# A new opening for an 8-core two-layer gated-attention kernel: chunks centred on TensorE, chunk 0 ahead, z and v in a bank each

## Chip, cores and metric

The kernel runs on all 8 cores of one Trainium2 chip, as one program. The metric is the time on the device in microseconds (us), that of the slowest core. Each core has its own engines: TensorE (PE, with its weight loads PEld), VectorE (DVE), ScalarE (ACT), GpSimd (POOL) and SyncE (SP), which here only issues DMAs.

## What is computed

The input x is (4, 32, 128, 64): batch, channels, T, Q. Two layers of the same kind follow each other, "intra" along Q and "inter" along T. The reference, cut to one layer:

```python
u = (x - mu) / sqrt(var + EPS) * g + b        # norm over the 32 channels
f = _unfold(u)                                # windows of 2 positions: tokens of 64 features
q = f @ Wq * Dk ** -0.5; k = f @ Wk; v = f @ Wv
gk = log_sigmoid(f @ Wg1 @ Wg2) / 32.0
# in chunks of 32 tokens, 4 heads of 32: cumulated gates, masked scores, a state carried on
o = gated_linear_attention(q, k, gk, v)
o = o / sqrt(mean(o * o, -1) + EPS) * gn
g = (o * silu(f @ Wr)) @ Wo
y = _deconv1d(g, ct_w, ct_b) + x              # transposed convolution and residual
```

## The kernel before, in words

Each core has one batch entry and half of Q. Partitions hold 4 groups of 32 channels. The engines' streams are written by hand, one function for each engine inside `build`, in the order in which the engine is to run them; semaphores are the only link between them. Every engine runs its list strictly in order, so the place of a call in the list matters as much as what it waits for.

**Opening.** x comes in four chunks of 128 x 520 (`load_x`, SP). For each chunk c: `mean_x` (PE, L957) multiplies by a block matrix of 1/32 (`ones32`, filled by DVE, L801 to L804), `center` (DVE, L652) subtracts, `square_x` (ACT, L387) squares, `var_x` (PE, L960) averages the squares, `log_x` and `exp_x` (ACT, together `rstd_x`) make the reciprocal root, `norm_x` (DVE, L659) scales, `split_hi` (ACT, L407) and `split_lo` (DVE, L669) write the result as two f16 parts U0. Tokens F for group 0 are made from U0 by copies on the engines (`copy_hi` on ACT, `copy_lo` on DVE, two for each part and chunk), for the other groups by DMAs (`load_group`, SP). The weights of layer 0 are issued by ACT, those of layer 1 by GpSimd (`load_weights`). `multiply_gate` (PE) multiplies Wg1 by Wg2, `copy_gate_weight` (DVE) copies it, `weights_hi` and `weights_lo` (DVE, L619 to L631) split all weights into f16 parts, `multiply_head`/`prepare_head` do the same for the output weights, `prepare_norm` scales gamma and beta (gb), `prepare_sums` casts the matrix tri.

**Main work.** Layer 0 has 8 groups g of two halves each (kh = 0 to 15), layer 1 has 8 groups of one half each (kh = 16 to 23). For each half: `project_gv` (PE, L971) makes the gate input z and v side by side, 4 tiles of tokens times 2 products (f16 high and low part) of 256 columns, into pGV; `gate_exp` (ACT, L421), `cap_gate` (DVE, L675), `gate_log` (ACT, L432), `max_gate` (DVE, L682) turn z into the gate, `copy_v` (ACT, L427) takes v, `split_gate_hi` (DVE) and `split_gate_lo` (GpSimd, for half 0 and half 16 DVE) split the gate, `sum_gate` (PE, L1014) cumulates it into pC, `decays` (ACT, L438) makes eq and ek, `project_qk` (PE) and `decay_q`/`decay_k` (DVE) make QI and ki. Then scores, mask, attention, the factors, and the heads `head0`, `head1`. pGV is one tensor over two banks, tiles x (z, v) x 128, so either bank holds z and v of two tiles. The next `project_gv` waits for `max_gate` of the half before (L982). The loops at L524, L840 and L1166 hold the steady order of layer 0; chunks 2 and 3 of x go through inside or just before them.

The lines that matter below: the PE opening L1143 to L1165, the ACT opening L503 to L523, the DVE opening L801 to L839, SP L309 to L320, GpSimd L341 to L364. Before the change PE starts like this:

```python
for c in range(2):
    pe.wait_ge(x_in[c], DMA)
    mean_x(c)
var_x(0)
multiply_gate(0, pC)
var_x(1)
```

## Time and profile before

| what | us |
|---|---|
| median of 3 runs | 201.97 (201.08 to 204.04) |
| the profiled execution's own time | 200.6 |
| span of its slowest core (core 6) | 198.8 |
| spans of the 8 cores | 194.1 to 198.8 |
| PE busy in the span | 169.0 (85%) |
| DVE busy | 159.3 (80%) |
| ACT busy | 134.7 (68%) |
| GpSimd busy | 50.8 (26%) |

The profile records one execution, every instruction with start and duration, for each core. The span runs from the first to the last instruction of a core. In a timeline, an instruction that had to wait has in brackets how long its engine was idle before it and what released it. Busy shares are means over stages with different limits, so they don't say what an edit of the opening is worth.

### The profile page before, as it was taken

How to read it: one execution, taken by the hardware profiler on the slowest of the kernel's cores; microseconds unless marked ns; L12 is line 12 of the kernel's file. 1: busy time of each engine (PE TensorE's matmuls, PEld its weight loads, DVE VectorE, ACT ScalarE, POOL GpSimd, SP SyncE). 2: the span in 40 equal slices, each digit the busy share in tenths (PEclk: the TensorE clock that was granted, in tenths of full speed). 3: DMA queues.
4: the chain of work that ended last, by engine and by line, in shares of the span. 5: the costliest groups of instructions: out<-in, count | busy, mean ns of one | idle time of the engine just before them, and what ended most of it. 6: DMA issues, size and time to landing. Idle time of an engine off the chain costs nothing.

```text
span 198.8 us, 5541 instructions; the slowest of 8 cores (194.1 to 198.8 us)
## 1 busy us (share of the span) xinstructions
PE 169.0 (85%) x2116; PEld 115.6 (58%) x2116; DVE 159.3 (80%) x272; ACT 134.7 (68%) x257; POOL 50.8 (26%) x49
## 2 busy tenths in 40 slices
PE   2796588798898999999999788889799999999941
PEld 2463365576676666665566367666566666664611
DVE  3748956899898989898987664578888988987995
ACT  2259558796979797879465846646669769766760
POOL 8400022222242424242402100020222422421330
PEclk9999979999999999999999969999999999999995
DMA  6800214531414141411110001100010010000101
GB/s 128 251 22 14 38 32 78 109 107 31 77 27 75 33 71 38 74 38 31 30 29 1 3 8 23 48 20 23 7 26 18 13 30 0 3 2 3 53 16 40
DMA packets 21594, 8.32 MB, mean 42 GB/s; under 512 B 17280, under 2 KB 20448, under 8 KB 21568
## 3 DMA queue, kind: packets, MB, share of 16 engines
q1 hardware_dynamic: 20976, 7.27, 16.2%
...
q10 hardware_dynamic: 416, 0.35, 0.7%
...
q14 instruction: 9, 0.07, 0.1%
HBM read 2.52 MB, written 0.52 MB: 15 GB/s over the span
## 4 chain that ended last, share of the span: by engine, by line
PE 46%; DVE 25%; issue 15%; ACT 10%; DMA 1%; DVEq 1%; ACTq 0%
PE pAO L1069 8%; PE pAO L1085 4%; ACT gln L436 4%; DVE AT L730 3%; PE pAO L1102 3%; DVE ki L722 3%; DVE gcap L680 3%; PE pGV L986 3%; DVE Z L791 2%; PE pQK L992 2%; PE pAO L1119 2%; PE pGV L987 2%; PE pQK L993 2%; PE pAO L1039 2%; PE pC L1025 2%
## 5 line engine op out<-in xcount | busy, mean ns | idle before, releaser
L352 POOL TENSOR_TENSOR gate_lo<-gate,gate_hi 128x512 f16<-128x512 f32 x22 | 26.4, 1198 | 106.5 <-DVE gate_hi L694 106.5
L986 PE MATMUL pGV<-Whi,F 128*128 128x256 f16 x96 | 23.2, 280 | 5.9 <-DVE gate L687 3.1
L360 POOL TENSOR_TENSOR og<-o_r,fac 128x512 f32<-128x512 f32 x14 | 18.4, 1313 | 34.6 <-issue 17.6
L687 DVE SCALAR_TENSOR_TENSOR gate<-pGV,gln 128x512 f32<-128x512 f32 x24 | 16.6, 691 | 11.8 <-ACT gln L436 11.3
L987 PE MATMUL pGV<-Wlo,F 128*128 128x256 f16 x96 | 23.1, 280 | 0.0
L736 DVE TENSOR_TENSOR AT<-pAO,CONST 128x1024 f32<-128x1024 f32 x16 | 19.5, 1217 | 0.5 <-PE pAO L1069 0.5
L730 DVE TENSOR_TENSOR AT<-pAO,CONST 128x1024 f32<-128x1024 f32 x16 | 19.5, 1216 | 0.5 <-PE pAO L1039 0.3
L425 ACT ACTIVATE gexp<-pGV 128x512 f32<-128x512 f32 x24 | 14.4, 598 | 7.5 <-PE pGV L987 7.5
L1069 PEld LDWEIGHTS pAO<-QI,ki 32*128 32x128 f32 x256 | 15.5, 186 | 6.6 <-issue 5.4
L436 ACT ACTIVATE gln<-gcap 128x512 f32<-128x512 f32 x24 | 15.2, 633 | 5.9 <-DVE gcap L680 5.8
L1069 PE MATMUL pAO<-QI,ki 32*128 32x128 f32 x256 | 18.6, 283 | 0.2 <-issue 0.2
L1039 PE MATMUL pAO<-Qbd,ki 128*64 128x128 f32 x256 | 17.5, 279 | 1.1 <-ACT xln L395 1.1
L1025 PE MATMUL pC<-tri,gate_hi 128*128 128x128 f16 x96 | 13.7, 222 | 4.0 <-issue 3.6
L993 PE MATMUL pQK<-F,Wlo 128*128 128x512 f16 (+1 forms) x48 | 17.0, 354 | 0.0
L992 PE MATMUL pQK<-F,Whi 128*128 128x512 f16 (+1 forms) x48 | 16.4, 356 | 0.5 <-DVE ki L722 0.5
L481 ACT ACTIVATE osq<-pAO 128x512 f32<-128x512 f32 x16 | 9.7, 605 | 10.3 <-PE pAO L1085 10.2
L1039 PEld LDWEIGHTS pAO<-Qbd,ki 128*64 128x64 f32 x256 | 13.6, 136 | 5.1 <-issue 2.5
L722 DVE TENSOR_TENSOR ki<-pQK,ek 128x512 f32<-128x512 f32 x24 | 16.4, 683 | 0.1
L986 PEld LDWEIGHTS pGV<-Whi,F 128*128 128x128 f16 x96 | 9.6, 100 | 11.4 <-issue 8.8
L448 ACT ACTIVATE eq<-pC 128x256 f32<-128x256 f32 (+1 forms) x24 | 10.7, 445 | 8.0 <-PE pC L1026 7.9
L715 DVE TENSOR_TENSOR QI<-pQK,eq 128x256 f32<-128x256 f32 (+1 forms) x24 | 12.2, 509 | 4.2 <-ACT eq L448 3.9
L1102 PE MATMUL pAO<-osq,ones 128*128 128x512 f32 x22 | 11.6, 609 | 3.6 <-DVE o_r L751 3.6
...
## 6 DMA issues: line engine op xcount, KB each, us to landing
Qbd<-QI SPq DMA_DIRECT2D x64, 32.0 KB, 1.9
...
F<-U1hi SPq DMA_DIRECT2D x14, 32.0 KB, 1.9
F<-U1lo SPq DMA_DIRECT2D x14, 32.0 KB, 1.9
...
```

What stands on the lines that cost most here:

```text
L352: nc.gpsimd.tensor_tensor(gate_lo[kh % 2][:], gate[kh % 2][:], gate_hi[kh % 2][:], ALU.subtract).then_inc(gate_lo_ready, 1)
L360: nc.gpsimd.tensor_tensor(og[:, g % PG, :], o_r[g % 2][:], fac[:], ALU.mult).then_inc(og_ready, 1)
L436: nc.scalar.activation(gln[kh % 2][:], gcap[kh % 2][:], ACT.Ln, bias=1.0).then_inc(gln_ready, 1)
L722: nc.vector.tensor_tensor(ki[kh % NK][:], pK, ek[kh % 2][:], ALU.mult).then_inc(ki_ready, 1)
L730: nc.vector.tensor_tensor(to[:].rearrange("p (a w q) -> p a w q", w=2, q=OWN), pA[:, x, :].rearrange("p (a q) -> p a q", q=OWN).unsqueeze( ...
L736: nc.vector.tensor_tensor(to[:].rearrange("p (a t) -> p a t", t=P), pA.rearrange("p x (j t) -> p (x j) t", t=P), mask1.unsqueeze(1).broadc ...
L986: nc.tensor.matmul(o, tok, Whi[n][:, 0:2, :].rearrange("p a n -> p (a n)"), start=True, stop=False)
L987: last = nc.tensor.matmul(o, tok, Wlo[n][:, 0:2, :].rearrange("p a n -> p (a n)"), start=False, stop=True)
L992: nc.tensor.matmul(to, Whi[n][:, m, :], moving, start=True, stop=False)
L993: return nc.tensor.matmul(to, Wlo[n][:, m, :], moving, start=False, stop=True)
L1039: a = nc.tensor.matmul(pA[w * WIN:(w + 1) * WIN, x, j * H * OWN:(j + 1) * H * OWN], ki[kh % NK][:, line * WIN:(line + 1) * WIN], Qbd[g % 2 ...
L1069: a = nc.tensor.matmul(pA[:, i, t], ki[kh % NK][r, t], QI[g % 2][r, t], start=True, stop=True)
```

## The change

- `center_x(c)` on PE: chunks 0 and 1 are multiplied by CEN, a block matrix I - 1/32, straight into PSUM (pXC); there is no mean and no subtraction for them. ACT squares them from PSUM and DVE's norm reads them from PSUM. CEN is an input of its own and is the first DMA of ACT; cols is now issued after the large weights.
- PE starts with 3 products without use (`keep_clock(WARM, pC)`), then `center_x(0)`, `multiply_gate(0)`, `center_x(1)`, `var_x(0)`, `var_x(1)`, 6 more products without use. The gate weight and the heads of layer 1 stand behind `project_gv(1)`, ahead of `sum_gate(0)`.
- Chunk 0 goes through alone: ACT and DVE bring it to F and do the exp of gate 0 before chunk 1's exp, norm and split. For half 1 DVE makes all four copies. Group 1 is loaded half by half (`load_half`).
- Squares of chunks 2 and 3 go from ACT to GpSimd. GpSimd fills Qbd first and issues layer 1's weights only once layer 0's large ones have landed. `load_x(2)` goes ahead of CONST.
- z and v: each has a bank of pGV; `project_gv` makes z with 8 products of 128 columns, then v with 8. The exp waits for z alone, `copy_v` for v; the next v waits for `copy_v`. pC moves to the fourth bank of pAO.
- `weights_hi(1)` and `weights_lo(1)` go to the end of step g = 1, x = 0 of layer 0; `center(3)` goes ahead of `cap_gate(3)`; `mean_x(3)` ahead of `sum_gate(2)`; `var_x(2)` behind `sum_gate(1)`; `copy_v` later in ACT's opening.

```diff
+WARM = 3
...
+def centring():
+
+    return np.kron(np.eye(PG), np.eye(C) - 1.0 / C).astype(np.float32)
...
-        pGV = ctx.enter_context(nc.psum_tensor("pGV", [P, TILES, 2, P], F32))
-        pC = ctx.enter_context(nc.psum_tensor("pC", [P, S], F32))
+        pGV = ctx.enter_context(nc.psum_tensor("pGV", [P, 2, TILES, P], F32))
...
-        pX = [pA, pQK, pA, pAO[:, 1:3], pGV0, pQ, pGV0, pO]
+        pX = [pQK, pQK, pA, pAO[:, 1:3], pGV0, pQ, pGV0, pO]
+        pXC = [pA, pAO[:, 2:4]]
...
# SP
             load_x(0)
             load_x(1)
+            load_x(2)
             sp.dma_start(CONST[:, :], const).then_inc(const_in, DMA)
-            load_x(2)
             load_x(3)
-            load_group(1)
+            load_half(0, sp)
+            load_half(1, sp)
...
# GpSimd
-            load_weights(1, pool)
             for m in range(2):
                 nc.gpsimd.memset(Qbd[m][:], 0.0).then_inc(q_zeroed, 1)
+            pool.wait_ge(w_in[0]["proj"], DMA)
+            load_weights(1, pool)
...
+            square_x(2)
...
             for kh in range(1, 3):
                 split_gate_lo(kh)
+            square_x(3)
...
# ACT
+            act.dma_start(CEN[:, :], cen).then_inc(cen_in, DMA)
             load_weights(0, act)
...
             act.wait_ge(zeroed, 3)
             square_x(0)
+            rstd_x(0)
             square_x(1)
-            rstd_x(0)
-            rstd_x(1)
-            for c in range(2):
-                split_hi(c)
-                copy_hi(c)
+            split_hi(0)
+            copy_hi(0)
+            log_x(1)
             gate_exp(0)
+            exp_x(1)
+            split_hi(1)
+            gate_log(0)
             copy_v(0)
-            gate_log(0)
             gate_exp(1)
-            copy_v(1)
             gate_log(1)
             decays(0)
-            square_x(2)
+            copy_v(1)
             gate_exp(2)
-            copy_v(2)
             gate_log(2)
             decays(1)
+            copy_v(2)
             rstd_x(2)
...
# DVE
+            copy_gate_weight(0, pGV1)
             prepare_norm(0)
-            center(0)
-            center(1)
-            copy_gate_weight(0, pC)
             weights_hi(0)
+            norm_x(0)
             weights_lo(0)
-            norm_x(0)
+            split_lo(0)
+            copy_lo(0)
             norm_x(1)
-            for c in range(2):
-                split_lo(c)
-                copy_lo(c)
-            prepare_norm(1)
-            for n in range(2):
-                prepare_head(n, pHead[n])
-            copy_gate_weight(1, pO)
             cap_gate(0)
-            prepare_sums(0)
-            weights_hi(1)
+            split_lo(1)
             max_gate(0)
+            copy_lo(1)
             split_gate_hi(0)
             split_gate_lo(0)
+            prepare_sums(0)
+            cap_gate(1)
             center(2)
-            prepare_sums(1)
-            cap_gate(1)
-            weights_lo(1)
             max_gate(1)
             decay_q(0)
             split_gate_hi(1)
             decay_k(0)
             cap_gate(2)
+            copy_gate_weight(1, pO)
+            for n in range(2):
+                prepare_head(n, pHead[n])
+            prepare_norm(1)
             max_gate(2)
...
                     if g == 1 and x == 0:
                         split_lo(3)
+                        weights_hi(1)
+                        weights_lo(1)
...
# PE
+            def center_x(c):
+                for i in range(2):
+                    last = nc.tensor.matmul(pXC[c][:, i, 0:LNW[c] // 2], CEN[:], x_chunk(c)[:, i, :], start=True, stop=True)
+                last.then_inc(cx_done, 1)
...
                 for j in range(TILES):
-                    o = pGV[:, j, :, :].rearrange("p a n -> p (a n)")
                     tok = tokens(kh)[:, j * P:(j + 1) * P]
-                    nc.tensor.matmul(o, tok, Whi[n][:, 0:2, :].rearrange("p a n -> p (a n)"), start=True, stop=False)
-                    last = nc.tensor.matmul(o, tok, Wlo[n][:, 0:2, :].rearrange("p a n -> p (a n)"), start=False, stop=True)
-                last.then_inc(gv_done, 1)
+                    nc.tensor.matmul(pGV[:, 0, j], tok, Whi[n][:, 0, :], start=True, stop=False)
+                    last = nc.tensor.matmul(pGV[:, 0, j], tok, Wlo[n][:, 0, :], start=False, stop=True)
+                last.then_inc(z_done, 1)
+                if kh > 0:
+                    pe.wait_ge(v_ready, kh)
+                for j in range(TILES):
+                    tok = tokens(kh)[:, j * P:(j + 1) * P]
+                    nc.tensor.matmul(pGV[:, 1, j], tok, Whi[n][:, 1, :], start=True, stop=False)
+                    last = nc.tensor.matmul(pGV[:, 1, j], tok, Wlo[n][:, 1, :], start=False, stop=True)
+                last.then_inc(v_done, 1)
...
-            for c in range(2):
-                pe.wait_ge(x_in[c], DMA)
-                mean_x(c)
+            keep_clock(WARM, pC)
+            pe.wait_ge(cen_in, DMA)
+            pe.wait_ge(x_in[0], DMA)
+            center_x(0)
+            multiply_gate(0, pGV1)
+            pe.wait_ge(x_in[1], DMA)
+            center_x(1)
             var_x(0)
-            multiply_gate(0, pC)
+            pe.wait_ge(xln_ready, 1)
             var_x(1)
-            multiply_gate(1, pO)
-            for n in (1, 0):
-                multiply_head(n, pHead[n])
+            keep_clock(6, pGV0)
+            pe.wait_ge(wraw_ready[0], 1)
             pe.wait_ge(w_ready[0], 1)
             project_gv(0)
             pe.wait_ge(xln_ready, 2)
...
             project_gv(1)
+            pe.wait_ge(xn_ready, 2)
+            multiply_gate(1, pO)
+            for n in range(2):
+                multiply_head(n, pHead[n])
             pe.wait_ge(tri_ready[0], 1)
             sum_gate(0, 0)
             project_gv(2)
             project_qk(1)
+            sum_gate(1, 0)
             var_x(2)
-            sum_gate(1, 0)
```

## Rows read from the trace of the kernel before

**Rows 1.** View of all cores: span, mean granted TensorE clock.
```profile
core 6: 198.8 us, clock 0.971
core 7: 195.4 us, clock 0.966
```
**Rows 2.** Timeline of DVE, core 6: start us, duration us, engine, line, operation, out<-in.
```profile
39.15 0.69 DVE L687 SCALAR_TENSOR_TENSOR gate<-pGV,gln 128x512 f32<-128x512 f32 x1 [0.69 <-ACT gln L436]
```
**Rows 3.** Timeline of DVE, core 7.
```profile
35.48 0.69 DVE L687 SCALAR_TENSOR_TENSOR gate<-pGV,gln 128x512 f32<-128x512 f32 x1 [0.70 <-ACT gln L436]
```
**Rows 4.** Timeline of core 6, 0 to 8 us: DVE and GpSimd.
```profile
1.07 0.52 DVE L804 MEMSET ones<- 32x32 f32 x4
...
3.64 3.56 POOL L346 MEMSET Qbd<- 128x2048 f32 x2
3.64 3.59 DVE L613 TENSOR_SCALAR gb<-cols 128x2 f32<-128x2 f32 x1 [2.05 <-DMA cols<-in_cols]
```
**Rows 5.** Timeline of core 6, 3 to 27 us, PE alone.
```profile
3.56 1.21 PE L954 MATMUL pAO<-X,ones 128*128 128x260 f32 x2 [3.56 <-DMA X<-in_x]
...
9.78 1.07 PE L955 MATMUL pAO<-xsq,ones 128*128 128x260 f32 x2
...
10.78 0.79 PE L938 MATMUL pC<-Wgate 32*128 32x128 f32 x2
...
11.50 1.24 PE L954 MATMUL pQK<-xsq,ones 128*128 128x260 f32 x2
...
12.53 1.07 PE L955 MATMUL pQK<-xsq,ones 128*128 128x260 f32 x2
...
17.25 0.37 PE L986 MATMUL pGV<-Whi,F 128*128 128x256 f16 x1 [1.83 <-DVE F L650]
...
21.80 0.27 PE L986 MATMUL pGV<-Whi,F 128*128 128x256 f16 x1 [0.63 <-DVE gate L687]
```
**Rows 6.** Timeline of core 3, PE: arrival of chunk 0.
```profile
4.80 1.21 PE L954 MATMUL pAO<-X,ones 128*128 128x260 f32 x2 [4.80 <-DMA X<-in_x]
```
**Rows 7.** Timeline of core 6, DVE, in layer 0.
```profile
64.25 0.69 DVE L687 SCALAR_TENSOR_TENSOR gate<-pGV,gln 128x512 f32<-128x512 f32 x1 [0.70 <-ACT gln L436]
```
**Rows 8.** Timeline of core 6, ACT, in layer 1.
```profile
158.03 0.60 ACT L425 ACTIVATE gexp<-pGV 128x512 f32<-128x512 f32 x1
```
**Rows 9.** DMA issues: queue, operation, KB each, us from issue to landing.
```profile
Wgate<-in_gate ACTq DMA_DIRECT2D x1, 32.0 KB, 4.2
...
cols<-in_cols ACTq DMA_DIRECT2D x1, 2.0 KB, 2.9
```
**Rows 10.** Timeline of core 6, 11 to 18 us: ACT and DVE.
```profile
11.94 0.49 DVE L623 TENSOR_SCALAR Whi<-Wraw 128x640 f16<-128x640 f32 x1
...
12.46 0.83 DVE L628 SCALAR_TENSOR_TENSOR Wlo<-Wraw,Whi 128x640 f16<-128x640 f32 x1
...
13.64 0.69 ACT L395 ACTIVATE xln<-pQK,eps 128x520 f32<-128x520 f32 x1 [1.39 <-PE pQK L955]
...
15.66 1.28 ACT L419 ACTIVATE F<-U0hi 32x512 f16<-32x512 f16 x2
...
16.50 0.61 DVE L650 COPY F<-U0lo 32x512 f16<-32x512 f16 x2
```
**Rows 11.** Windows of 2 us, core 6: busy us by engine, granted clock, DMA share, GB/s.
```profile
24.00:26.00 2.00, 0.54 (x5) 0.51 (x6) 2.00 (x5) 1.88 (x4) 0.00 (x0) 1.00 0.00 0
...
28.00:30.00 2.00, 2.00 (x12) 1.51 (x12) 0.69 (x1) 0.25 (x1) 0.00 (x0) 0.50 0.27 58
```
**Rows 12.** Page, groups by line: busy us, mean ns of one, idle before.
```profile
L360 POOL TENSOR_TENSOR og<-o_r,fac 128x512 f32<-128x512 f32 x14 | 18.4, 1313 | 34.6 <-issue 17.6
```
**Rows 13.** Chain that ended last: start us, us, engine and line.
```profile
125.04 0.64 ACT gln L436
...
128.12 0.06 PE pC L1026
...
149.78 0.11 PE pGV L987
```

More of the change, by code:

```diff
@@ L99, in piece_of, with build @@
     return [p for p, groups in enumerate(PIECES) if g in groups][0]
-def build(nc, x, xres, const, layers, out):
+def build(nc, x, xres, const, cen, layers, out):
     ctx = ExitStack()
@@ L120, in build @@
         ones32 = sb("ones32", [P, P])
+        CEN = sb("CEN", [P, P])
         tri = ring("tri", 2, [P, P], F16)
@@ L179, in build @@
         f_copied = [sem(f"f_copied{i}") for i in range(3)]
-        gv_done, gexp_ready, v_ready = sem("gv_done"), sem("gexp_ready"), sem("v_ready")
+        f_half = [sem(f"f_half{i}") for i in range(2)]
+        z_done, v_done, gexp_ready, v_ready = sem("z_done"), sem("v_done"), sem("gexp_ready"), sem("v_ready")
         gcap_ready, gln_ready, gate_ready = sem("gcap_ready"), sem("gln_ready"), sem("gate_ready")
@@ L264, in build, with load_half @@
         COPY_OF = (0, 1, LN0 + LN1 - 2)
+        def load_half(i, eng):
+            for a in range(2):
+                eng.wait_ge((hi_ready, lo_ready)[a], i + 1)
+                for k in range(KS):
+                    row = (a * KS + k) * C
+                    lines = U0[a][C:2 * C, i, :].rearrange("p (l w) -> p l w", w=POS)
+                    tokens = F[1][row:row + C, i, :].rearrange("p (l w) -> p l w", w=WIN)
+                    eng.dma_start(tokens, lines[:, :, k:k + WIN]).then_inc(f_half[i], DMA)
         block = ctx.enter_context(nc.Block())
@@ L387, in square_x @@
             def square_x(c):
-                act.wait_ge(xc_ready, c + 1)
-                if c > 1:
+                if c < 2:
+                    act.wait_ge(cx_done, c + 1)
+                    of = pXC[c][:, :, 0:LNW[c] // 2]
+                else:
+                    act.wait_ge(xc_ready, c - 1)
                     act.wait_ge(var_done, c - 1)
-                nc.scalar.activation(flat_chunk(c, xsq[c % 2]), flat_chunk(c, xc[c % 2]), ACT.Square).then_inc(xsq_ready, 1)
+                    act.wait_ge(xsq_ready, c)
+                    of = flat_chunk(c, xc[c % 2])
+                nc.scalar.activation(flat_chunk(c, xsq[c % 2]), of, ACT.Square).then_inc(xsq_ready, 1)
             def log_x(c):
@@ L416, in copy_hi @@
                     act.wait_ge(r_done, G0 + 1 - NF)
-                for k in range(KS):
+                for k in range(KS if i != 1 else 0):
                     to, part = copied_tokens(i, 0, k)
@@ L647, in copy_lo @@
                     dve.wait_ge(r_done, G0 + 1 - NF)
-                for k in range(KS):
-                    to, part = copied_tokens(i, 1, k)
-                    nc.vector.tensor_copy(to, part).then_inc(f_copied[i], 1)
+                for a in ((0, 1) if i == 1 else (1,)):
+                    for k in range(KS):
+                        to, part = copied_tokens(i, a, k)
+                        nc.vector.tensor_copy(to, part).then_inc(f_copied[i], 1)
             def center(c):
-                dve.wait_ge(mean_done, c + 1)
-                if c > 1:
+                dve.wait_ge(mean_done, c - 1)
+                if c > 3:
                     dve.wait_ge(xn_ready, c - 1)
@@ L686, in max_gate @@
                     dve.wait_ge(gate_lo_ready, kh - 1)
-                nc.vector.scalar_tensor_tensor(gate[kh % 2][:], pGV[:, :, 0, :], -1.0 / UW, gln[kh % 2][:],
+                nc.vector.scalar_tensor_tensor(gate[kh % 2][:], pGV[:, 0], -1.0 / UW, gln[kh % 2][:],
                                                ALU.mult, ALU.max).then_inc(gate_ready, 1)
@@ L838, in _ @@
             decay_k(1)
+            prepare_sums(1)
             norm_x(2)
@@ L847, in _ @@
                         mask_scores(g - 1, 1)
+                    elif g == 0:
+                        center(3)
                     if b < KH0:
@@ L863, in _ @@
                         split_gate_hi(b)
-                    if g == 0 and x == 0:
-                        center(3)
                     if a < KH0:
@@ L1174, in _ @@
                         project_qk(a)
-                        sum_gate(a, (a - 1) // 2)
                     if g == 0 and x == 0:
@@ L1180, in _ @@
                         mean_x(3)
+                    if a < KH0:
+                        sum_gate(a, (a - 1) // 2)
                     if g == 0 and x == 1:
@@ L1307 @@
         residual = own.transpose(2, 0, 1, 3).reshape(P, QL * T)
-        arrays = {"x": window, "xres": residual, "const": constants(half)} | {k: a[half] for k, a in weights.items()}
+        arrays = {"x": window, "xres": residual, "const": constants(half), "cen": centring()} | {k: a[half] for k, a in weights.items()}
         in_maps.append({f"in_{k}": _np.ascontiguousarray(a) for k, a in arrays.items()})
@@ L1314 @@
     layers = [{k: aps[f"in_{k}{n}"] for k in W_NAMES} for n in range(2)]
-    build(nc, aps["in_x"], aps["in_xres"], aps["in_const"], layers, out)
+    build(nc, aps["in_x"], aps["in_xres"], aps["in_const"], aps["in_cen"], layers, out)
     r = _run(nc, in_maps, core_ids=list(range(CORES)))
```

39 lines of the change are left out of this document (23 added, 16 removed).

## Prediction

> **What bounds the kernel now.** I read the view of all cores first. The profiled execution took 200.6 us; core 6 sets its end, with a span of 198.8, and core 7 is through in 195.4 [rows 1]; 1.8 us lie around the span. Then I looked where the cores part, at max_gate (L687) of half 4: core 6 reaches it at 39.15 [rows 2], core 7 at 35.48 [rows 3], 3.7 us sooner, which is about what core 7 is ahead at its end. So the cores part in the opening and then run in step: what the change gains or loses by half 4 goes through to the end.
>
> In the timeline of the opening the first thing to see is a stall: on DVE the scaling of gb, two columns, takes 3.59 us, from 3.64 to 7.23, as long as GpSimd fills Qbd [rows 4]. The first centring is the next instruction on DVE, though chunk 0 had landed at 3.56 [rows 5]. Then chunks 0 and 1 go through together, to project_gv(0) at 17.25 and project_gv(1) at 21.80 [rows 5]. PE runs at its slow level of 1.2 GHz there: 128 f32 columns take 0.43 us, 260 take 0.87. Later DVE sets the pace of layer 0; the one hole in its order before max_gate is 0.70 us, for the log [rows 7]. In layer 1 ScalarE's exp of the gates stands without any idle time before it [rows 8]: it waits for ScalarE, not for PE.
>
> **The new front, by core 6.** Call s the start of center_x(0). It needs chunk 0 (3.56), CEN and three warm-up products. CEN is issued where cols was, at 0.76. Nearest rows: cols took 2.9 us to land, Wgate, half of CEN's size, 4.2 [rows 9]: 3.7 to 5.0, and I take 4.0, near the small one, as it stands first in its queue. The ones on DVE are ready at 1.6 [rows 4]; three products of 128 columns are 3 x 0.43 = 1.3, to 2.9, hidden behind the data. On core 3 chunk 0 came at 4.80 [rows 6]: until now the stall hid that, now it counts.
>
> PE from s on: two products of center_x(0) 1.0 + 1.0 (as 9.78 to 10.78), multiply_gate 0.72 (10.78 to 11.50), center_x(1) 1.03 + 0.87, var_x(0) 0.87 + 1.07 [rows 5]. That is s + 6.6 for the end of var_x(0), since multiply_gate and center_x(1) now stand ahead of it: 10.6 with s = 4.0, against 9.78 + 1.07 = 10.85 now. The stall of 3.6 us and the centring on DVE (0.7) go, and 0.25 us of it is left as gain: the wait moves into PE's queue.
>
> Chunk 0 alone from there: log 0.70, exp 0.65, norm 0.75 (weights_lo's kind, 0.83 for 640 columns), split_hi 0.67, its two copies 1.28, hand-overs in between; on DVE weights_lo 0.83, split_lo 0.75 and two copies 0.61 end at the same time [rows 10]. F of half 0 is complete at s + 10.9. PE meanwhile waits for square 1, which stands behind exp 0 (s + 8.7), then var_x(1) 2.1, then six keep_clock products of 0.43, 2.6. At 1.2 GHz that ends at s + 13.2; at 2.4 GHz the copies decide, s + 11.2. So project_gv(0) starts at 17.2 or 15.2, against 17.25.
>
> **Chunk 1 is late.** exp_x(1) stands behind gate_exp(0), norm_x(1) ahead of cap_gate(0), and DVE makes all four copies for half 1. From project_gv(0) on: z 0.6, gate_exp 0.6, exp 0.6, norm 0.7, split_hi 0.7, split_lo 0.7, max_gate(0) 0.65, copies 4 x 0.3 = 1.2, with hand-overs 5.85, or 6.3 where z runs at 1.2 GHz. Now it is 4.55 (17.25 to 21.80) [rows 5]. So project_gv(1) starts at 23.5 (slow) or 21.1 (fast), against 21.80.
>
> **From project_gv(1) to max_gate of half 4.** Core 6 takes 17.35 us for it (21.80 to 39.15), with a stretch at half clock in it, 0.50 at 28 to 30 [rows 11]. An estimate without that stretch: var_x(2) and sum_gate(1), 16 products that took twice their time, 0.87 + 0.44, and project_gv(3)'s start, 0.2, make 1.5, so 15.85. The edits: z is ready 0.44 earlier for halves 1 and 2, 0.9 in all. weights_lo(1) (0.82) leaves, but gate weight, heads and gb of layer 1 take its place, mostly in the wait for the log. center(3) now stands ahead of cap_gate(3) and waits for v of half 3, project_qk(2) and mean_x(3), 0.4 + 0.7 + 1.05 behind max_gate(2), which costs some 0.5. Net -0.4: 15.45. The squares of chunks 2 and 3 on GpSimd, priced as its product over 512 columns, 1.31 [rows 12], end before the split_gate_lo behind them has its input: 0, and 1.3 each if that cover is gone. Against the gain stands a hole of 3 us on PE ahead of project_gv(1), which waits for the copies: after such a hole the clock was half here (PE busy 0.54 of 2 us at 24 to 26, then half clock [rows 11]), and multiply_gate(1) with both heads (1.0 us, 2.0 at half clock) now stands in front of sum_gate(0), and so of eq(0), copy_v(1) and gate_exp(2). I take 1.5 us where the clock had been up, 0.8 where PE was slow and so busy up to the hole; the ends are 0 and 2.5.
>
> **Moved into layer 0.** weights_hi(1) 0.49 and weights_lo(1) 0.83 [rows 10] go into step g = 1, after split_lo(3), where DVE has no hole; with the overlap of neighbours 1.25.
>
> **z and v apart.** In each of 24 halves 16 products of 128 columns stand for 8 of 256. The chain shows 0.11 us from one 256-column product to the next and 0.06 for 128 columns with fresh weights each [rows 13], by their sums 16 x 0.055 = 8 x 0.11: nothing. DVE's order binds in layer 0 and ScalarE's in layer 1, so z in a bank of its own gains nothing there. At the change of layers the exp of half 16 does wait for PE, and the log follows right behind exp and copy [rows 13]: -0.44. The Trainium skill, "TensorE: Matmul & The Clock Gate", Back-to-back issue gap, gives some 81 ns for 128 columns in a stream of weight loads and products; an estimate from that page is 16 x 81 = 1.3 us, 0.4 more per half. The 0.06 of the row does not agree, and the row decides.
>
> **Sum**, core 6, at max_gate of half 4, weights included. Slow clock in front: 23.5 + 15.45 + 0.8 + 1.25 = 41.0 against 39.15, +1.85, less 0.44: +1.4. Fast: 21.1 + 15.45 + 1.5 + 1.25 = 39.3, +0.15, less 0.44: -0.3. A core with late data, as core 3, has 0.8 more in either. The slowest of eight counts, so I stand nearer to the slow value: +0.9. That makes the profiled execution 201.5; the median of the runs shown, 201.97, lies 1.4 above the profiled one, so I predict 202.9.
>
> **Rivals.**
> (a) The clock stays up. The new PE work is denser, and no core is at 1.2 GHz after 9 us. For it: core 7, whose lead is of this kind [rows 3]. Against: the hole ahead of project_gv(1). The fast value without the 1.5: -0.3 - 1.5 = -1.8 to the median, 200.2; with hand-overs at their shortest -3, 199.0.
> (b) The slow clock meets the queue, the side of slower. It decides where PE is at 1.2 GHz from project_gv(1) on: multiply_gate(1) with heads +1.0, z and v +0.9, sum_gate(0) +0.45 all stand ahead of eq(0), 2.5 in place of 0.8, and on a core with late data 0.8 more: +1.4 + 1.7 + 0.8 = +3.9, 205.9.
> (c) GpSimd's fill of Qbd, now from 0.85 to 4.4, holds DVE's fills of ones (0.52 us for four of them [rows 4]) as it held gb. The warm-up then begins at 4.45 and center_x(0) at 5.8 in place of 4.0: +1.8 on core 6, +1.0 on a late one, together with the forecast about 204. By the Trainium skill, "SBUF — State Buffer", Who interferes with whom, a VectorE instruction with at most one SBUF input and outside the two-port modes does not contend with GpSimd; by that rule this rival falls. No row shows a fill of DVE beside a long one of GpSimd.
> (d) z apart from v costs 0.1 us in each half after all: 24 x 0.1 = +2.4 on the forecast, 205.3. Against it [rows 13].
>
> **Chances.** Forecast 0.50, (a) 0.22, (b) 0.15, (c) 0.06, (d) 0.07. The likeliest alone holds 201.3 to 204.5. The range takes in (a) and (b): 199.5 to 205.9. 2%, 4 us, is about what a measurement of this kernel can tell from no change. Faster than that, under 197.9, needs (a) at more than its full price: 0.06. Slower, over 206.0, needs (b) with (c) or (d): 0.12. Within: 0.82.
>
> **What would show it.** Right: center_x(0) at 4 to 5 us, var_x(0) ending 6.6 after it, project_gv(0) at 15 to 17.5, project_gv(1) 5.9 to 6.3 later with a hole on PE ahead of it, DVE's steps in layer 0 no shorter than now, step 1 longer by the weights, exp of half 16 nearer to its project_gv by 0.44. Wrong: project_gv(1) before 20.5 on every core, ones ready only after 4 us, or steps of the loops that are longer or shorter than now.

## The result, and the profile after

The changed kernel takes 203.16 us as a median, against 202.05 for the kernel before on the same chip; the ratio is 1.0083, with a 95% interval of 1.0058 to 1.0109: about 1.7 us slower, within the 2%. The ratio compares fast runs alone and leaves out those in which the cores of one die ran slower, as one of 212.17 us before. The view of all cores, which answers to [rows 1], shows that they lie close together now, between 199.2 and 201.2 us (194.1 to 198.8 before):

```profile
core 0: 201.2 us, clock 0.965
...
core 6: 201.1 us, clock 0.950
core 7: 199.5 us, clock 0.966
```

The timeline of core 0, the slowest, over the opening (PE, DVE and GpSimd; start us, duration us, then engine, line, operation). It answers to [rows 4 to 6]:

```profile
0.84 3.55 POOL L363 MEMSET Qbd<- 128x2048 f32 x2
...
1.07 0.52 DVE L840 MEMSET ones<- 32x32 f32 x4
...
1.65 1.65 PE L984 MATMUL pAO<-ones 128*128 128x128 f32 x6 [1.65 <-DVE ones L840]
...
4.79 2.10 PE L997 MATMUL pAO<-X,CEN 128*128 128x260 f32 x4 [1.49 <-DMA CEN<-in_cen]
...
6.82 0.79 PE L973 MATMUL pGV<-Wgate 32*128 32x128 f32 x2
...
7.54 2.10 PE L997 MATMUL pAO<-X,CEN 128*128 128x260 f32 x4
...
9.43 0.24 DVE L646 TENSOR_SCALAR gb<-cols 128x2 f32<-128x2 f32 x1 [1.49 <-DMA cols<-in_cols]
...
10.30 1.07 PE L990 MATMUL pQK<-xsq,ones 128*128 128x260 f32 x2
...
13.41 1.21 PE L989 MATMUL pQK<-xsq,ones 128*128 128x260 f32 x2 [2.04 <-ACT xsq L425]
...
15.16 0.61 DVE L684 COPY F<-U0lo 32x512 f16<-32x512 f16 x2
15.28 2.13 PE L984 MATMUL pGV<-ones 128*128 128x128 f32 x12
...
17.24 0.22 PE L1027 MATMUL pGV<-Whi,F 128*128 128x128 f16 x1
...
23.16 0.23 PE L1027 MATMUL pGV<-Whi,F 128*128 128x128 f16 x1 [3.33 <-DVE F L684]
...
25.79 1.05 POOL L370 TENSOR_TENSOR xsq<-xc 128x520 f32<-128x520 f32 x1 [14.46 <-DVE xc L691]
```

To be seen: the stall of gb (3.59 us in [rows 4]) is gone, 0.24. In its place PE waits for CEN until 4.79. F of half 0 is complete at 15.16 + 0.61 = 15.77, but the six products without use (x12, as each f32 product is two records) run on, and project_gv(0) starts at 17.24, where it was on core 6 before (17.25). The row at 23.16 is project_gv(1): PE had stood idle for 3.33 us for its copies. What follows on the same core, in windows of 2 us (busy us of PE, PEld, DVE, ACT and GpSimd, then the granted clock, which answers to [rows 11]):

```profile
20.00:22.00 2.00, 0.00 (x0) 0.00 (x0) 1.54 (x4) 1.57 (x3) 0.00 (x0) 1.00 0.04 7
22.00:24.00 2.00, 0.84 (x10) 0.84 (x11) 1.84 (x6) 0.00 (x0) 0.00 (x0) 0.85 0.31 52
24.00:26.00 2.00, 2.00 (x13) 1.58 (x11) 1.67 (x5) 1.23 (x2) 0.21 (x1) 0.50 0.05 7
26.00:28.00 2.00, 2.00 (x18) 1.88 (x18) 0.48 (x1) 0.38 (x2) 0.84 (x1) 0.50 0.03 8
28.00:30.00 2.00, 1.40 (x14) 1.14 (x12) 1.85 (x4) 1.48 (x4) 1.12 (x1) 0.50 0.06 16
30.00:32.00 2.00, 2.00 (x17) 1.54 (x16) 1.93 (x7) 1.28 (x3) 0.04 (x1) 0.94 0.20 50
```

PE does nothing from 20 to 22, and from 24 to 30 it is granted half its clock, 1.2 GHz (with some of either window beside it, 0.85 and 0.94), with DVE down to 0.48 of 2 us at 26 to 28. DVE on core 0 from max_gate of half 3 (36.68), half 4 (41.13, answers to [rows 2, 3]) to half 6:

```profile
34.95 0.70 DVE L691 TENSOR_TENSOR xc<-X,pAO 128x520 f32<-128x520 f32 x1 [0.19 <-PE pAO L990]
...
36.68 0.69 DVE L723 SCALAR_TENSOR_TENSOR gate<-pGV,gln 128x512 f32<-128x512 f32 x1 [0.70 <-ACT gln L471]
...
41.13 0.69 DVE L723 SCALAR_TENSOR_TENSOR gate<-pGV,gln 128x512 f32<-128x512 f32 x1 [0.70 <-ACT gln L471]
...
49.72 0.48 DVE L656 TENSOR_SCALAR Whi<-Wraw 128x640 f16<-128x640 f32 x1
50.23 0.82 DVE L661 SCALAR_TENSOR_TENSOR Wlo<-Wraw,Whi 128x640 f16<-128x640 f32 x1
...
53.56 0.69 DVE L723 SCALAR_TENSOR_TENSOR gate<-pGV,gln 128x512 f32<-128x512 f32 x1
```

**Where the time went.** I read the same few starts on all eight cores of each profiled execution. The table has their means in us from the start of the span, and the spans; it holds the experiments too (7 is the same kernel as 12). A mean moves by some tenths from one execution to the next (before and experiment 1 have the same opening and part by 0.3), so small differences are read from the ratios alone.

| kernel | project_gv(0) | project_gv(1) | max_gate half 4 | half 6 | half 16 | span, mean / longest | ratio (95%) |
|---|---|---|---|---|---|---|---|
| before | 16.1 | 20.7 | 37.7 | 48.8 | 123.3 | 196.6 / 198.8 | 1 |
| changed | 16.5 | 22.6 | 40.6 | 53.0 | 127.3 | 200.4 / 201.2 | 1.0083 (1.0058 to 1.0109) |
| 1 | 16.4 | 21.0 | 37.4 | 48.8 | 123.0 | 195.9 / 197.1 | 0.9923 (0.9886 to 0.9959) |
| 2 | 14.5 | 19.1 | 36.2 | 48.4 | 122.9 | 196.4 / 199.3 | 0.9951 (0.9915 to 0.9987) |
| 3 | 16.3 | 22.3 | 38.1 | 50.5 | 124.6 | 197.3 / 200.0 | 1.0025 (0.9996 to 1.0053) |
| 4 | 16.5 | 22.7 | 39.6 | 52.0 | 126.2 | 199.5 / 201.0 | 1.0056 (1.0031 to 1.0082) |
| 5 | 16.6 | 22.8 | 41.2 | 52.4 | 126.7 | 199.6 / 200.8 | 1.0083 (1.0049 to 1.0116) |
| 6 | 14.4 | 19.0 | 35.1 | 47.0 | 120.9 | 194.6 / 197.2 | 0.9873 (0.9836 to 0.9910) |
| 8 | 16.5 | 22.7 | 39.4 | 51.0 | 125.6 | 198.6 / 200.1 | 1.0060 (1.0033 to 1.0087) |
| 9 | 13.9 | 20.2 | 37.9 | 50.4 | 124.2 | 198.1 / 201.5 | 1.0026 (0.9988 to 1.0063) |
| 10 | 15.0 | 19.6 | 35.5 | 46.6 | 120.5 | 193.5 / 194.3 | 0.9798 (0.9762 to 0.9834) |
| 11 | 14.3 | 19.8 | 37.6 | 48.7 | 122.6 | 195.7 / 196.9 | 0.9891 (0.9851 to 0.9932) |
| 12 | 14.6 | 19.3 | 35.9 | 47.0 | 121.1 | 194.3 / 196.1 | 0.9807 (0.9764 to 0.9849) |

Changed against before, by the means: project_gv(0) +0.4; from there to project_gv(1) +1.5 (6.1 for 4.6); to half 4 +0.9 (17.9 for 17.1); to half 6 +1.3; at the change of layers -0.4. The longest span grew by less (+2.4) than the mean (+3.9): before, four cores end at 198.2 to 198.8 and four at 194.1 to 195.4, and the change leaves none of the early ones.

Half clock behind project_gv(1) is not new. Before, five of the eight cores meet a stretch of it ahead of max_gate of half 4 and take 16.7 to 19.3 us from project_gv(1) to there; the three that don't take 15.85. Changed, all eight meet it and take 17.8 to 18.0. So the change put the dip on every core and took nothing worth naming off what lies beneath it (15.8 in experiment 3, where no core meets it).

### The profile page after: what moved, and what is told of

It is laid out like the page before. It is cut to its first block, busy times and chain, and to the rows that moved or that the text cites. A ratio compares the mean times of both kernels' runs of the same rounds, so it can differ in the third digit from the quotient of the medians.

```text
span 201.2 us, 5980 instructions; the slowest of 8 cores (199.2 to 201.2 us)
## 1 busy us (share of the span) xinstructions
PE 170.7 (85%) x2326; PEld 123.4 (61%) x2326; DVE 156.4 (78%) x272; ACT 132.1 (66%) x253; POOL 52.9 (26%) x51
## 3 DMA queue, kind: packets, MB, share of 16 engines
q1 hardware_dynamic: 21040, 7.27, 16.3%
## 4 chain that ended last, share of the span: by engine, by line
PE 52%; DVE 19%; issue 13%; ACT 9%; DMA 4%; SPq 1%; DVEq 1%; ACTq 0%
PE pAO L1117 8%; PE pAO L1150 5%; PE pAO L1133 4%; DVE ki L758 3%; PE pQK L1040 3%; ACT gln L471 3%; DVE Z L827 2%; PE pQK L1041 2%; DVE gcap L716 2%; PE pAO L1106 2%; DVE AT L766 2%; PE pAO L1073 2%; PE pAO L997 2%; PE pAO L1087 2%; DMA CEN<-in_cen 2%
## 5 line engine op out<-in xcount | busy, mean ns | idle before, releaser
L723 DVE SCALAR_TENSOR_TENSOR gate<-pGV,gln 128x512 f32<-128x512 f32 x24 | 16.6, 691 | 10.8 <-ACT gln L471 10.2
L459 ACT ACTIVATE gexp<-pGV 128x512 f32<-128x512 f32 x24 | 14.3, 597 | 7.1 <-PE pGV L1028 7.0
L1027 PE MATMUL pGV<-Whi,F 128*128 128x128 f16 x96 | 14.4, 229 | 5.2 <-DVE F L684 3.3
L1150 PE MATMUL pAO<-osq,ones 128*128 128x512 f32 x28 | 15.3, 629 | 3.9 <-DVE o_r L787 3.9
L1087 PE MATMUL pAO<-Qbd,ki 128*64 128x128 f32 x256 | 17.5, 279 | 0.8 <-ACT xln L429 0.8
L483 ACT ACTIVATE eq<-pAO 128x256 f32<-128x256 f32 (+1 forms) x24 | 10.7, 447 | 9.5 <-PE pAO L1074 9.5
L1073 PE MATMUL pAO<-tri,gate_hi 128*128 128x128 f16 x96 | 13.6, 222 | 3.5 <-issue 3.5
L1041 PE MATMUL pQK<-F,Wlo 128*128 128x512 f16 (+1 forms) x48 | 16.6, 345 | 0.0
L758 DVE TENSOR_TENSOR ki<-pQK,ek 128x512 f32<-128x512 f32 x24 | 16.4, 684 | 0.1
L1034 PE MATMUL pGV<-Whi,F 128*128 128x128 f16 x96 | 14.5, 230 | 0.7 <-ACT v L465 0.6
```

Of the source, the lines that this page charges most:

```text
L758: nc.vector.tensor_tensor(ki[kh % NK][:], pK, ek[kh % 2][:], ALU.mult).then_inc(ki_ready, 1)
L1027: nc.tensor.matmul(pGV[:, 0, j], tok, Whi[n][:, 0, :], start=True, stop=False)
L1041: return nc.tensor.matmul(to, Wlo[n][:, m, :], moving, start=False, stop=True)
L1087: a = nc.tensor.matmul(pA[w * WIN:(w + 1) * WIN, x, j * H * OWN:(j + 1) * H * OWN], ki[kh % NK][:, line * WIN:(line + 1) * WIN], Qbd[g % 2 ...
L1150: nc.tensor.matmul(p_ms(g), ones32[:], osq[:], start=True, stop=True).then_inc(ms_done, 1)
```

## The experiments

**1. z and v apart, alone.** The kernel before with this and nothing else:

```diff
-        pGV = ctx.enter_context(nc.psum_tensor("pGV", [P, TILES, 2, P], F32))
+        pGV = ctx.enter_context(nc.psum_tensor("pGV", [P, 2, TILES, P], F32))
...
-                    nc.tensor.matmul(o, tok, Whi[n][:, 0:2, :].rearrange("p a n -> p (a n)"), start=True, stop=False)
+                    nc.tensor.matmul(pGV[:, 0, j], tok, Whi[n][:, 0, :], start=True, stop=False)
```

> The kernel before with nothing but the split of z and v into a bank each (16 products of 128 columns for 8 of 256, exp waits for z, copy_v for v). Theory (the split is free in the steps and worth 0.44 us at the change of layers; the changed kernel's profile also shows its steps of layer 1 at 7.39 instead of 7.445 us, 8 x 0.055 = 0.4): 0.8 us less, ratio 0.996, and max_gate of half 4 as far behind project_gv(1) as before or 0.9 nearer. Rival d (fresh weights for each 128 columns cost 0.1 us a half): 2.4 us more, ratio 1.012, steps of layer 0 longer than 9.87 us.

0.9923. Layer 0's steps keep their 9.87; half 15 to half 16 takes 30.28 where it took 30.71 (-0.43). And each step of layer 1 from half 17 on takes 7.36, before 7.43: the prediction had nothing for it, the expectation 0.4 us in all. In the timeline of ACT before, core 6, at one step:

```profile
150.01 0.63 ACT L470 ACTIVATE rln<-ecap 128x512 f32<-128x512 f32 x1
150.59 0.60 ACT L425 ACTIVATE gexp<-pGV 128x512 f32<-128x512 f32 x1
```

The same two instructions in this experiment, timeline of ACT on core 7:

```profile
155.93 0.63 ACT L471 ACTIVATE rln<-ecap 128x512 f32<-128x512 f32 x1
156.45 0.60 ACT L425 ACTIVATE gexp<-pGV 128x512 f32<-128x512 f32 x1
```

Neither exp waits, but with z in one bank it follows rln by 0.52, before by 0.58. The exp reads the same elements, now in one piece in one bank instead of in four pieces over two; which of the two differences counts, no run shows. Over the eight halves of layer 1 that is 0.5 us, with the change of layers 1.0. Some of it is given back: the project_gv of half 17 waits for its tokens now, in the timeline of core 0

```profile
123.75 0.23 PE L986 MATMUL pGV<-Whi,F 128*128 128x128 f16 x1 [0.93 <-DMA F<-U1lo]
```

and half 16 to half 17 takes 4.98 on the mean, before 4.77. That leaves some 0.7 us; the ratio says 1.6, its interval 0.8 to 2.3. What makes the rest, if it is there, is open: in these two executions three cores meet half clock ahead of half 4, before five did.

**2. GpSimd fills first, alone.** The kernel before, with Qbd filled ahead of the issues of layer 1's weights:

```diff
-            load_weights(1, pool)
             for m in range(2):
                 nc.gpsimd.memset(Qbd[m][:], 0.0).then_inc(q_zeroed, 1)
+            load_weights(1, pool)
```

> The kernel before with one move: GpSimd fills Qbd ahead of its DMAs for the weights of layer 1, as in the changed kernel. Theory (the 3.6 us stall of gb was worth little because what stood behind it was not alone on the path): the stall in DVE goes, center(0) starts when mean_x(0) ends, 5.7 to 7.0 us by core instead of 7.26, and the late cores set the end: 0.3 to 1.0 us less, ratio 0.995 to 0.999. Rival (the stall was fully on the path and the new order wasted it): 1.5 us less or more, ratio under 0.993. Rival c (GpSimd's fill holds DVE's fills of ones): ones ready at 4.4 instead of 1.6 and 1 us more, ratio 1.005.

0.9951. project_gv(0) comes 1.6 sooner on the mean, half 4 by 1.5, half 6 by 0.4 only. Six cores keep their 11.1 us from half 4 to half 6; cores 6 and 7, the slowest here, take 15.3 and 15.7. Core 7 shows who takes it back:

```profile
35.83 1.58 SPq L320 DMA_DIRECT2D XRES<-in_xres  x1
37.46 8.35 SPq L306 DMA_DIRECT2D Qbd<-QI  x12
40.04 0.68 DVE L687 SCALAR_TENSOR_TENSOR gate<-pGV,gln 128x512 f32<-128x512 f32 x1
43.25 1.57 PEld L1039 LDWEIGHTS pAO<-Qbd,ki 128*64 128x64 f32 x16 [4.39 <-DMA Qbd<-QI]
43.25 1.97 PE L1039 MATMUL pAO<-Qbd,ki 128*64 128x128 f32 x16 [4.22 <-DMA Qbd<-QI]
```

XRES, 512 KB in one transfer, is issued on SP's queue right ahead of the small copies into Qbd, and PE waits for these for 4.22 us. That XRES is the cause is put to the test in 7. The Trainium skill, "DMA: Bandwidth & Descriptors", Two DMAs through the same engine are not ordered, says that within one queue of a DMA engine the descriptors start in order; the wait of 4.22 us is in line with it.

**3. The clock held up in the hole.** The changed kernel, with products without use before project_gv(1):

```diff
             mean_x(2)
+            pe.wait_ge(xn_ready, 2)
+            keep_clock(12, pO)
             project_gv(1)
```

> The changed kernel with 12 more products without use on PE, behind mean_x(2), in the hole of 3.3 us ahead of project_gv(1) (a wait for norm_x(1) ahead of them, since they write its bank). Nothing else moves. Theory (the clock at 1.2 GHz from project_gv(1) to sum_gate(1) is the effect of that hole and costs 1.5 to 2.3 us by half 4): granted clock 1.00 from 22 to 30 us, max_gate of half 4 some 16 us behind project_gv(1) instead of 17.97 on core 0, ratio to the kernel before 0.998 to 1.000 where the changed kernel has 1.008. Rival (the delay is the order of the queues alone): clock up but under 0.4 us won, ratio 1.006 or more.

1.0025. Windows of core 0, the columns as above:

```profile
24.00:26.00 2.00, 1.47 (x19) 1.22 (x20) 1.89 (x5) 1.58 (x4) 1.54 (x2) 1.00 0.05 11
26.00:28.00 2.00, 1.84 (x15) 1.20 (x14) 2.00 (x7) 1.55 (x4) 0.14 (x1) 1.00 0.21 54
```

Clock 1.00 where the changed kernel has 0.50. From project_gv(1) to half 4 it takes 15.8 on the mean, in place of 17.9: the dip cost 2.2 us there. The whole gains 1.2 (1.0083 less 1.0025), where 1.7 to 2.1 was expected. The mean span falls by 3.1, the longest only from 201.2 to 200.0: on core 7 project_gv(1) comes at 23.6, 1.2 later than the mean, and the slowest core counts.

**4. Real work in the hole.** The changed kernel, with multiply_gate(1) and the heads ahead of project_gv(1):

```diff
-            project_gv(1)
             pe.wait_ge(xn_ready, 2)
             multiply_gate(1, pO)
             for n in range(2):
                 multiply_head(n, pHead[n])
+            project_gv(1)
```

> The changed kernel with multiply_gate(1) and both heads moved from behind project_gv(1) into the hole of PE ahead of it. Theory (they stand in front of sum_gate(0), and so of eq(0), copy_v(1) and gate_exp(2)): 1.0 us off at full clock and 2.0 at half, plus what 1 us of work in the hole does for the clock: max_gate of half 2 5.4 to 6.5 us behind project_gv(1) instead of 7.85, ratio to the kernel before 0.998 to 1.002. Rival (sum_gate(0) waits for gate_lo(0) and tri and then for nothing else, the heads are hidden): under 0.4 us won, ratio 1.006 or more.

1.0056, where 0.998 to 1.002 was expected; its interval overlaps that of the changed kernel. Half 2 does come 1.2 nearer to project_gv(1), 6.1 for 7.3, as expected. But one microsecond of work in a hole of three holds the clock on two cores only, 4 and 5: these reach half 4 in 15.7 us from project_gv(1). On the other six the clock still falls behind project_gv(1), and they take 17.2 to 17.5.

**5. Layer 1's weights out of step 1.** The changed kernel, with weights_hi(1) and weights_lo(1) behind decay_k(1):

```diff
             decay_k(1)
-            prepare_sums(1)
+            weights_hi(1)
+            weights_lo(1)
             norm_x(2)
+            prepare_sums(1)
...
-                        weights_hi(1)
-                        weights_lo(1)
```

> The changed kernel with weights_hi(1) and weights_lo(1) moved from the end of step g = 1 to behind decay_k(1), where DVE waits for the norm of chunk 2. Theory (in step 1 DVE has no hole, so they cost their full 1.28 us there; max_gate of half 5 to half 6 is 6.90 us in the changed kernel against 5.63 before): half 5 to half 6 back at 5.63 us, some 0.5 us of it given back ahead of norm_x(2): 0.8 us less than the changed kernel, ratio to the kernel before 1.004. Rival (DVE is not the bound in step 1, PE or ScalarE sets the end there): under 0.3 us, ratio 1.007 or more.

1.0083, as if nothing had been done; 1.004 was expected, and the interval (1.0049 to 1.0116) hides less than 0.7 us. Half 5 to half 6 is back from 6.90 to 5.64, but half 4 comes 0.6 later: behind decay_k(1) there is no hole either, and one of the two even takes double there. By the starts, half 6 is 0.6 sooner in all; the ratio shows nothing of it. Core 0:

```profile
32.31 1.17 POOL L379 TENSOR_TENSOR gate_lo<-gate,gate_hi 128x512 f16<-128x512 f32 x1 [2.63 <-DVE gate_hi L730]
32.75 1.08 DVE L656 TENSOR_SCALAR Whi<-Wraw 128x640 f16<-128x640 f32 x1
33.86 0.82 DVE L661 SCALAR_TENSOR_TENSOR Wlo<-Wraw,Whi 128x640 f16<-128x640 f32 x1
```

The product of 1.08 ran beside GpSimd's split of a gate (32.31 to 33.48); in the changed kernel, at 49.72 with GpSimd idle, it took 0.48.

**6. z and v, and the fill.** Experiments 1 and 2 together.

> The kernel before with two parts of the change: z and v in a bank each (alone 0.992) and Qbd filled first (alone 0.995). Theory A (both gains lie on the path and add): 0.9875. Theory B (the opening gains until the DMAs of Qbd for half 1 wait behind the 512 KB of XRES; in the run with Qbd filled first cores 6 and 7 were 4.5 us ahead at half 5 and lost 4.2 in one wait for Qbd): on some core PE waits 2 to 4 us for Qbd between 38 and 46 us, and the ratio stays at 0.990 to 0.993.

0.9873, the sum of the two (0.9923 - 0.0049 = 0.9874). They add up, though PE waits for the copies into Qbd as in experiment 2, on seven cores for 0.8 to 2.9 us. Core 0:

```profile
42.81 1.09 PE L1046 MATMUL pAO<-Qbd,ki 128*64 128x128 f32 x16 [2.88 <-DMA Qbd<-QI]
```

**7 and 12. The bulk load spread out.** As 6, with XRES in four parts; 12 is 7 a second time, beside the next three.

```diff
-            sp.dma_start(XRES[:, :], xres).then_inc(xres_in, DMA)
             for kh in range(2, KH0):
                 spread_q(kh)
+                if 6 <= kh < 10:
+                    part = slice((kh - 6) * T * QL // 4, (kh - 5) * T * QL // 4)
+                    sp.dma_start(XRES[:, part], xres[:, part]).then_inc(xres_in, DMA)
```

> As the run before it, and XRES is loaded in four parts behind spread_q of halves 6 to 9 instead of in one piece ahead of spread_q(2). Theory B (XRES in front of Qbd takes back what the opening gains): no wait of PE for Qbd over 0.5 us, spans of all cores within 2.5 us of each other, ratio 0.980 to 0.985. Theory A (the DMAs are not the limit): as the run before it within 0.2%.

> The same kernel as z and v apart, Qbd first, XRES in parts, once more beside the two built on it. Theory: ratio 0.979 to 0.985, PE waits under 0.5 us for Qbd on every core. Rival (the first measurement was low by chance): 0.987 or more, as without XRES in parts.

0.9809 (0.9752 to 0.9865) and 0.9807. No long wait for Qbd is left: at most 0.9 us in 7 and 0.7 in 12, a little over the 0.5 expected. Core 7 of run 12:

```profile
39.95 1.09 PE L1048 MATMUL pAO<-Qbd,ki 128*64 128x128 f32 x16 [0.52 <-DMA Qbd<-QI]
```

Half 4 to half 6 is at 11.1, in 6 it was 11.9: 0.8 us. The ratios put it at 0.65%, 1.3 us, with intervals that overlap. So the long waits were the work of XRES; what that is worth lies near 1 us.

**8. The changed kernel mended.** I now held the hole, the weights and XRES for the causes, and undid all three: heads and 8 products without use ahead of project_gv(1), weights as in 5, XRES as in 7.

```diff
-            project_gv(1)
             pe.wait_ge(xn_ready, 2)
+            keep_clock(8, pO)
             multiply_gate(1, pO)
             for n in range(2):
                 multiply_head(n, pHead[n])
+            project_gv(1)
```

> The changed kernel with the four repairs together: heads of layer 1 and 8 products without use in PE's hole ahead of project_gv(1), weights of layer 1 behind decay_k(1), XRES in four parts. Theory (the new opening loses by these places and not by centring on PE or by taking chunk 0 ahead): the products hold the clock (1.2 alone), the order of the heads 0.5 to 1, the weights 0.8, together 3 to 3.5 us off the changed kernel: ratio 0.991 to 0.994, level with z and v apart alone. Rival (taking chunk 0 ahead costs by itself, 5.9 against 4.55 us from project_gv(0) to project_gv(1)): project_gv(1) stays at 21 to 23 us, and the ratio ends 0.6% or more above that of z and v, Qbd and XRES without the new opening.

1.0060, where 0.991 to 0.994 was expected. The theory falls: it still stands 2.5% above 7, and it is no better than experiment 3 alone (1.0025). The clock stays at 1.00 from 18 to 32 us on core 0, and half 5 to 6 has lost its extra (5.64), but half 2 to 3 takes 6.25, in experiment 3 5.26, since the weights stand there now. At the change of layers six of the eight cores meet half clock in this execution and take 31.3 for 30.3, in experiment 3 one does. And project_gv(0) and project_gv(1) are as late as ever (16.5, 22.7). What costs most lies ahead of these, in the order of the opening itself.

**9. A lean front.** The changed kernel, with var_x(0) ahead of multiply_gate(0) and without the six products.

```diff
             center_x(0)
-            multiply_gate(0, pGV1)
             pe.wait_ge(x_in[1], DMA)
             center_x(1)
             var_x(0)
+            multiply_gate(0, pGV1)
...
-            keep_clock(6, pGV0)
```

> The changed kernel with multiply_gate(0) behind var_x(0) instead of ahead of center_x(1), and without the six products ahead of project_gv(0). Theory (these two set the start of project_gv(0): multiply_gate stands 0.72 us in the chain of chunk 0, and the six products end up to 2.3 us after the copies): var_x(0) ends 5.9 us after center_x(0) starts instead of 6.6, project_gv(0) starts some 10.3 us after it instead of 11.1 to 13.1, 1 to 2 us off the changed kernel: ratio to the kernel before 0.998 to 1.003. Rival (without the products PE is at 1.2 GHz from project_gv(0) to project_qk(0) and the clock takes it back): project_gv(0) earlier, but max_gate of half 4 not, ratio 1.006 or more.

1.0026. PE of core 0:

```profile
9.41 0.48 PE L973 MATMUL pGV<-Wgate 32*128 32x128 f32 x2
11.52 0.68 PE L989 MATMUL pQK<-xsq,ones 128*128 128x260 f32 x2 [1.62 <-ACT xsq L425]
12.03 0.60 PE L990 MATMUL pQK<-xsq,ones 128*128 128x260 f32 x2
14.02 0.27 PE L1027 MATMUL pGV<-Whi,F 128*128 128x128 f16 x1 [1.39 <-DVE F L684]
```

Now the copies release project_gv(0), at 14.02 (mean 13.9, 2.6 sooner), and all of the 2.6 is still there at half 4 by the means. The two edits were not run apart, but the traces part them, by means over the cores: F is complete 9.4 us behind the start of center_x(0) (changed: 10.9), and project_gv(0) follows F by 0.14, where the six products kept it for 1.3. The cores now lie far apart: core 0 is through in 195.4 at a mean clock of 0.969, core 2, whose project_gv(0) is 1.1 later, in 201.5 at 0.933. The slowest counts, so the ratio gains 1.2 us and not 2.6.

**10. Only the centring on PE.** Experiment 7 with center_x for chunks 0 and 1 and both chunks still together.

```diff
+            pe.wait_ge(cen_in, DMA)
             for c in range(2):
                 pe.wait_ge(x_in[c], DMA)
-                mean_x(c)
+                center_x(c)
             var_x(0)
             multiply_gate(0, pC)
+            pe.wait_ge(xln_ready, 1)
             var_x(1)
...
-            center(0)
-            center(1)
```

> The kernel with z and v apart, Qbd first and XRES in parts (ratio 0.981 so far), with chunks 0 and 1 centred by PE through CEN, both chunks still together, no other part of the new opening. Theory (the subtraction leaves the chain, 0.75 us, but CEN lands 0.4 to 0.6 us after chunk 0, so the start is later by that): project_gv(0) within 0.5 us of the same kernel without CEN, ratio within 0.3% of it. Rival (centring on PE is what makes the new opening slow): project_gv(0) more than 1 us later, ratio 0.5% or more above.

0.9798 against 0.9807 of 12: level, with project_gv(0) 0.4 later by the means. CEN is waited for, and still project_gv(0) comes well ahead of the changed kernel's; core 0:

```profile
4.19 2.07 PE L978 MATMUL pAO<-X,CEN 128*128 128x260 f32 x4 [4.19 <-DMA CEN<-in_cen]
...
14.24 0.27 PE L1006 MATMUL pGV<-Whi,F 128*128 128x128 f16 x1 [1.83 <-DVE F L666]
```

**11. Only chunk 0 ahead.** Experiment 7 with the changed order on ACT and DVE, and the copies still shared between them.

```diff
             square_x(1)
             rstd_x(0)
-            rstd_x(1)
-            for c in range(2):
-                split_hi(c)
-                copy_hi(c)
+            split_hi(0)
+            copy_hi(0)
+            log_x(1)
             gate_exp(0)
-            copy_v(0)
+            exp_x(1)
+            split_hi(1)
             gate_log(0)
+            copy_hi(1)
+            copy_v(0)
```

> The kernel with z and v apart, Qbd first and XRES in parts (ratio 0.981 so far), with chunk 0 taken ahead: norm, split and copies of chunk 0 and the exp of gate 0 before the exp, norm and split of chunk 1; ScalarE and DVE still share the copies of half 1; centring as before. Theory (what chunk 0 wins until project_gv(0), some 1.2 us, chunk 1 loses until project_gv(1)): project_gv(0) 1 us earlier, project_gv(1) 0.5 to 1.5 us later, ratio 0.3 to 0.8% above the same kernel in the old order. Rival (chunk 0 ahead is a gain by itself, the loss of the change lies in its places): project_gv(1) not later, ratio level or below.

0.9891, 0.8% above 12. project_gv(0) is only 0.3 sooner, with 1 us expected; project_gv(1) is 0.6 later, half 4 by 1.8. The windows of core 5 here:

```profile
26.00:28.00 2.00, 2.00 (x10) 1.39 (x9) 0.86 (x2) 1.28 (x3) 0.27 (x1) 0.50 0.23 60
28.00:30.00 2.00, 2.00 (x15) 1.51 (x14) 0.26 (x1) 0.00 (x0) 0.00 (x0) 0.58 0.40 72
```

And core 5 in run 12:

```profile
26.00:28.00 2.00, 2.00 (x19) 1.62 (x19) 0.69 (x1) 0.28 (x2) 0.00 (x0) 0.83 0.30 61
28.00:30.00 2.00, 1.42 (x18) 0.83 (x15) 1.36 (x3) 1.97 (x5) 0.83 (x1) 1.00 0.63 103
```

On core 5 PE is busy all through at 0.50, DVE at 0.86 and 0.26 of 2 us: the slow stretch lasts longer, and DVE, the engine that sets the pace, has nothing to do. But the clock is not all of it. Cores without half clock ahead of half 4 take 16.5 us to it from project_gv(1) here, in 12 15.8: 0.65 of the 1.8 is the order alone, 0.6 the later project_gv(1), and the rest, some 0.5, the clock.

## Why the prediction was right, and where it was not

The time (202.9 forecast, 203.16 measured), its sign and the order of events of the likeliest case hold; two sizes do not, and that the number came so near is in part luck. Step by step:

- **The start of center_x(0), 4.0 (3.7 to 5.0).** 3.99 to 4.80, mean 4.3, with the wait for CEN. Right, and so is that the stall's gain is nearly used up by it.
- **var_x(0) ends 6.6 later; F at + 10.9; the products without use decide project_gv(0).** On core 0 11.37 - 4.79 = 6.58, 15.77 - 4.79 = 10.98, and project_gv(0) at + 12.45. Over the cores it lies between + 11.1 (core 7) and + 13.1 (core 5), which are the fast + 11.2 and the slow + 13.2. (The parts given for the slow one, 8.7 + 2.1 + 2.6, add up to 13.4.) On seven cores the products decide, on core 7 F does. Experiment 9 has it 2.6 sooner without them and with var_x(0) first.
- **Chunk 1 late, 5.85 to 6.3.** 5.9 to 6.4. Right. Experiment 11 shows the price of chunk 0 ahead with shared copies; the changed kernel has all four on DVE and is longer there still (6.1 against 5.5 on the means).
- **project_gv(1) to half 4, 15.45 and a clock dip of 0.8 to 1.5.** The base is 0.3 short: experiment 3, with the clock up, has 15.76 on every core. The 15.85 that the prediction worked out for the kernel before without its slow stretch is what three cores of it take. The dip is the term that was mis-sized: with it 17.9 on the mean and 17.97 on core 0, so 2.2 by experiment 3 and 2.5 by the prediction's own base, at the upper end of its 0 to 2.5. Rival (b) had this price, and its mechanism is there: in the windows from 24 on multiply_gate(1), heads, z, v and sum_gate(0) stand at 0.50 ahead of eq(0). Its whole, +3.9, did not come: on the late core 0 project_gv(1) starts at 23.16, where the slow value with late data is 24.3, and z and v gave back more than it had.
- **GpSimd's squares cost nothing.** 1.05 us at 25.79, done before the next gate is ready for it. No experiment took them back alone.
- **Weights in step 1, 1.25.** Half 5 to 6 takes 6.90, before 5.63. The size is right. Nothing was gained by placing them behind decay_k(1) (experiment 5).
- **z and v apart: -0.44 at the change of layers, else nothing.** -0.44 is right, the rest is not: 0.07 in each step of layer 1, on the ACT side. The step from "DVE's order binds in layer 0 and ScalarE's in layer 1" to "gains nothing there" failed, as it took the order for the only thing that counts, and not how soon each instruction follows the one before (0.52 and 0.58 us behind rln in experiment 1). By the ratio the part gives 1.6 us, of which the steps and the change of layers show some 0.7.
- **Rivals.** (a) is out: no project_gv(1) before 21.5, and half clock behind it on all eight cores. (c) falls by the row at 1.07: the fills of ones took 0.52 beside GpSimd's fill, as long as without it. The trace agrees with the Trainium skill, "SBUF — State Buffer", Who interferes with whom, by which a VectorE instruction with at most one SBUF input, outside the two-port modes, does not contend with GpSimd. (d) falls by experiment 1; the 128-column products follow each other by 0.055.

So two errors, dip too small by about 1 us and z and v too small by 0.3 to 1.2, stand against each other; with the early steps right that left a miss of 0.3 us on the median and 0.8 on the difference (+1.7 by the ratio, +0.9 forecast). That they offset each other is luck. So is the last step: for the profiled execution 201.5 was forecast and 202.98 measured, 1.5 too little; the 1.4 added to come from it to the median was 0.2 in the changed kernel, and that made good most of the miss.

What the prediction did not see is that the kernel before had some four microseconds to give (12 and 10, 0.98), 2.6 of them by parts of this very change (6, 0.9873). GpSimd's fill ahead of its issues is worth 0.5% in the old order and was priced at 0.25 us in the new. z and v apart gives 0.8%, XRES in parts some 0.6%. Experiment 10 has all three with the centring on PE, 0.9798 (0.9762 to 0.9834), and beats both kernels; without the centring 7 and 12 do the same. What costs in the changed kernel: chunk 0 ahead 0.8% (11 against 12, so measured in the kernel of 12 and carried over), the products without use and multiply_gate(0) ahead of var_x(0) 0.6% (9), the dip 0.6% (3). Experiments 3 and 9 were not run together, and a part of 11's loss is the clock too, so whether these add up is open; so is what is left between the sum and the 2.8% that part the changed kernel from 10, of which XRES and the four copies on DVE are the parts that no run took back alone.
